# Two of eight channel groups of a deformable convolution sampled by dense matmuls, in the first image only

**Trace summary.** How to read it: one execution, slowest core, us unless ns; L and a number is a source line. 1 busy time by engine, 2 the same in 40 slices (tenths; PEclk the granted TensorE clock), 3 DMA queues, 4 the chain that set the end, 5 groups by cost and what they waited for, 6 DMA issues and landing times.

```text
span 24481.4 us, 129340 instructions
## 1 busy us (share of the span) xinstructions
PE 7952.7 (32%) x25976; PEld 5000.3 (20%) x25976; DVE 13209.2 (54%) x15067; ACT 3845.7 (16%) x7997; POOL 17612.5 (72%) x18468
## 2 busy tenths in 40 slices
PE   3001133431424224342334414253143422423044
PEld 2001121211312112121222212121131211311022
DVE  5434554458634675347743486445863467533554
ACT  1000000114001230003201141011300123000224
POOL 4777777777777777777777777777777777777720
PEclk6555566665756657665666656666576666655566
DMA  2222222232222322232222322223222222222211
GB/s 83 66 73 80 65 80 78 81 94 78 81 78 85 89 82 79 76 92 79 83 79 79 97 73 82 78 82 93 83 76 80 87 86 80 70 65 77 70 54 39
DMA packets 1047115, 1917.08 MB, mean 78 GB/s; under 512 B 326129, under 2 KB 532209, under 8 KB 1046642
## 3 DMA queue, kind: packets, MB, share of 16 engines
q0 software_dynamic: 591360, 1213.34, 18.4%
q1 hardware_dynamic: 455282, 699.16, 8.6%
HBM read 1587.18 MB, written 324.01 MB: 78 GB/s over the span
## 4 chain that ended last, share of the span: by engine, by line
POOL 71%; issue 24%; PE 2%; DVE 1%; DMA 0%; ACT 0%; POOLq 0%; SPq 0%; ACTq 0%; DVEq 0%
POOL gath L661 71%; PE psP L891 1%; PE psF L891 1%; PE psM L891 0%; DMA big<-in_embT,r 0%; PE psO L891 0%; DVE gath L1333 0%; DVE r L1199 0%; DVE big L1191 0%; DVE m L1196 0%; ACT R L712 0%; DVE samp L1542 0%; PE psM L957 0%; POOLq L658 0%; PE psO L1022 0%
## 5 line engine op out<-in xcount | busy, mean ns | idle before, releaser
L661 POOL DMA_INDIRECT gath<-table,win x18432 | 17582.1, 954 | 5835.0 <-issue 5835.0
L1535 DVE TENSOR_TENSOR gath<-gath,psW 128x4608 f32<-128x4608 f32 x512 | 2532.0, 4945 | 6183.8 <-DMA gath<-table,win 6183.8
L1542 DVE TENSOR_REDUCE samp<-gath 128x128 f32<-128x4608 f32 x512 | 4062.5, 7935 | 3.2
L806 ACT ACTIVATE psP<-big,nb,x1c 128x512 f32<-128x512 f32 x1792 | 1386.5, 774 | 1858.4 <-DVE dn L1333 1790.8
L879 ACT ACTIVATE sT<-psS 128x256 f32<-128x256 f32 x256 | 98.1, 383 | 10010.3 <-PE psS L1104 10010.3
L1333 DVE CUSTOM_DVE_ANT_0 psP<-psP,big 128x512 f32<-128x512 f32 x1792 | 1245.7, 700 | 643.2 <-ACT psP L806 577.1
L1104 PE MATMUL psS<-cst,samp 128*128 128x128 f32 x512 | 143.6, 373 | 3896.1 <-DVE samp L1542 3895.8
L891 PE MATMUL psF<-w_in,stg 128*128 128x256 f32 x4352 | 1281.5, 462 | 276.6 <-ACT stg L843 247.0
L891 PE MATMUL psP<-wx,R 128*128 128x512 f32 (+1 forms) x2048 | 1117.9, 683 | 171.6 <-ACT R L712 126.1
L891 PEld LDWEIGHTS psF<-w_in,stg 128*128 128x128 f32 x4352 | 1016.3, 238 | 548.6 <-issue 314.6
L891 PE MATMUL psM<-big 128*128 128x128 f32 x7168 | 1019.5, 310 | 147.4 <-DVE big L1218 147.4
(11 more groups left out here) (191 smaller groups left out, 13852.8 us busy)
## 6 DMA issues: line engine op xcount, KB each, us to landing
gath<-table,win POOLq DMA_INDIRECT x18432
xp<-x SPq DMA_DIRECT2D x384, 512.0 KB, 4.1
table<-R SPq DMA_DIRECT2D x238, 512.0 KB, 2.9
x<-xp SPq DMA_DIRECT2D x128, 512.0 KB, 2.9
R<-in_xT SPq DMA_DIRECT2D x112, 512.0 KB, 5.2
sampling<-wx SPq DMA_DIRECT2D x64, 720.0 KB, 3.6
win<-sampling SPq DMA_DIRECT2D x256, 180.0 KB, 2.4
xr<-in_xT SPq DMA_DIRECT2D x256, 128.0 KB
```

The source lines that it names most:

```text
L661: pool.indirect_dma_start(gath[:, slot, k, :], None, table[:, :], bass.IndirectOffsetOnAxis(ap=win[:, slot, k:k + 1].bitcast(U32), axis=0))\
L806: act.activation(wide[:, j % 2, :] if last else psP[:, j % 2, :], x02[:, 0, j * width:(j + 1) * width], ACT.Exp, bias=nb[:, 2, at(s * QT + ...
L1535: dve.tensor_tensor(quads, quads, wps[:, 4 * j * HK:4 * (j + 1) * HK].unsqueeze(2) .broadcast_to([P, HK * 4, GC]), ALU.mult).then_inc(S["c ...
L1542: return dve.tensor_reduce(samp[:, j * P:(j + 1) * P].rearrange("p (g c) -> p g c", g=G // 2), gath[:, slot, j * HK:(j + 1) * HK, :].rearr ...
```

**Starting point.**

| quantity | value |
|---|---|
| time, median of 2 runs | 24487.65 us (24487.45 to 24487.85) |
| profiled execution | 24483.22 us, its span 24481.4 us |
| GpSimd busy | 17612.5 us, 72% |
| VectorE busy | 13209.2 us, 54% |
| TensorE matmul busy | 7952.7 us, 32% |
| ScalarE busy | 3845.7 us, 16% |
| granted TensorE clock, mean | 0.627 |
| gathers | 18432, 954 ns each |
| chain that ended last | POOL 71%, issue 24%, PE 2% |

**Task.**

```python
def _L0_conv_ref(inputs, ...):          # G, K2 = 8, 9; GC = 32
    x_proj = inputs @ w_in + b_in
    x1 = gelu(layernorm(depthwise_conv_3x3(inputs) + dw_bias))
    offset = (x1 @ w_off + b_off).reshape(B, H, W, G, K2, 2)
    mask = softmax((x1 @ w_mask + b_mask).reshape(B, H, W, G, K2), axis=-1)
    px, py = pixel + kernel position + offset
    # each group: 9 points, each a bilinear mix of 4 pixels of the padded x_proj
    samp = _bilinear_gather(xg, px, py, Hp, Wp)
    out = jnp.sum(samp * mask[..., None], axis=4)
    return out @ w_out + b_out
x = x + _L0_conv_ref(_gn(x), ...)       # then codebook, linear attention, gate
```

**Modification.** In the first image, points 0 to 7 of groups 0 and 1 (DG, KD = 2, 8) are no longer gathered; 56 gathers per tile remain. For the 16 points, ln_e also stores positions and mask weights (dense_d). Per tile TensorE spreads them by selection matmuls, VectorE picks and reduces them to per-partition scalars, and ScalarE builds hat weights over rows (Ld) and columns (Rd). TensorE multiplies the two in eight halves into psP, ScalarE evicts each into Sd, and after every two halves TensorE contracts Sd with the image (Td) over 32 column pairs, 32 matmuls into psO. VectorE adds psO to the transposed sums before the output projection. The front: statistics start before the other constants are waited for, the normalisation is issued a chunk at a time between table entries, the depthwise convolution in nine pieces, and the squares of the codebook (codes) after the table.

```diff
+DG, KD = 2, 8
+NE = GK - DG * KD
+UNITS = 2 * DG
+HALVES = 2 * UNITS
+BLKS = 4
...
                             if k == 0:
-                                do("sum_a", n, par, half, part, first // 2 - SPLIT * part + i)
+                                if dense:
+                                    do("dense", n, par, half)
+                                do("sum_a", n, par, half, part, first // 2 - SPLIT * part + i, dense)
...
-                    for k in range(GK):
+                    points = range(GK)
+                    if dense:
+                        points = [*range(DG * K2, GK), *(g * K2 + KD for g in range(DG))]
+                    for e, k in enumerate(points):
                         pool.indirect_dma_start(
-                            gath[:, slot, k, :], None, table[:, :],
+                            gath[:, slot, e, :], None, table[:, :],
...
+            def dense(n, slot, half):                              # ScalarE
+                def build(v):
+                    h, g, i = v // 2 // DG, v // 2 % DG, v % 2
+                    act.wait_ge(S["d_scal"], n + 1)
+                    act.wait_ge(S["d_out"], n * (2 * HALVES) + 2 * (v - 1)) if v >= 2 else None
+                    hold(act)
+                    rows = [((2 * h + i) % 2) * 8 + (2 * h + i) // 2 * 4 + b for b in range(BLKS)]
+                    for b, r in enumerate(rows):
+                        act.activation(Ld[:, i, b, :], dconst("rowy"), ACT.Abs, scale=-1.0, bias=scal[:, r, DG + g:DG + g + 1])
+                        ins = act.activation(Rd[:, i, b, :], dconst("rowx"), ACT.Abs, scale=-1.0, bias=scal[:, r, g:g + 1])
+                    ins.then_inc(S["d_abs"], 1)
+                    act.wait_ge(S["d_abs"], n * HALVES + (v + 1))
+                    hold(act)
+                    for b, r in enumerate(rows):
+                        act.activation(Ld[:, i, b, :], Ld[:, i, b, :], ACT.Relu,
+                                       scale=scal[:, r, 3 * DG + g:3 * DG + g + 1], bias=scal[:, r, 2 * DG + g:2 * DG + g + 1])
+                    act.activation(Rd[:, i, :, :], Rd[:, i, :, :], ACT.Relu, scale=-1.0, bias=1.0).then_inc(S["d_built"], 1)
+                def evacuate(v):
+                    i = v % 2
+                    act.wait_ge(S["d_out"], n * (2 * HALVES) + 2 * (v + 1))
+                    if i == 0 and v:
+                        act.wait_ge(S["d_con"], n * UNITS + v // 2)
+                    hold(act)
+                    to = Sd[:, i * 32:(i + 1) * 32, :].rearrange("p (b q a) x -> p q b (a x)", q=2, a=4)
+                    for q in range(2):
+                        ins = act.activation(to[:, q, :, :], psP[:, q, :].rearrange("p (b n) -> p b n", b=BLKS), ACT.Copy)
+                    ins.then_inc(S["d_ev"], 1)
+                act.wait_ge(S["dc_ld"], 16)
+                build(0)
+                for v in range(HALVES):
+                    if v + 1 < HALVES:
+                        build(v + 1)
+                    evacuate(v)
...
+            def dense(n, slot, half):                              # TensorE
+                for quad in range(4):
...
+                    for b in range(BLKS):
+                        o = (quad // 2 * BLKS + b) * NV
+                        ins = mm(psP[:, quad % 2, o:o + NV], sel[r, b * P:(b + 1) * P], vin[r, slot, :])
+                    ins.then_inc(S["d_rows"], 1)
+                for v in range(HALVES):
+                    h, g, i = v // 2 // DG, v // 2 % DG, v % 2
+                    pe.wait_ge(S["d_built"], n * HALVES + (v + 1))
+                    if v:
+                        pe.wait_ge(S["d_ev"], n * HALVES + v)
+                    for q in range(2):
+                        r = slice(q * 64, q * 64 + 64)
+                        for b in range(BLKS):
+                            ins = mm(psP[:, q, b * P:(b + 1) * P], Ld[r, i, b, :], Rd[r, i, b, :])
+                        ins.then_inc(S["d_out"], 1)
+                    if i == 0:
+                        continue
+                    pe.wait_ge(S["d_ev"], n * HALVES + (v + 1))
+                    for x in range(32):
+                        ins = mm(psO[g * GC:(g + 1) * GC, h * 64:(h + 1) * 64], Td[:, g, x, :], Sd[:, :, x], x == 0, x == 31)
+                    ins.then_inc(S["d_con"], 1)
...
+            def dense(n, slot, half):                              # VectorE
...
+                dve.wait_ge(S["d_rows"], n * 4 + 12)
+                hold(dve)
+                dve.tensor_tensor(picked.rearrange("p (b m k) -> p b m k", b=2, k=KD),
+                                  psP[:, :, 0:8 * NV].rearrange("p b (m k) -> p b m k", k=KD),
+                                  dconst("rowk").unsqueeze(1).unsqueeze(1).broadcast_to([P, 2, 8 * 4 * DG, KD]), ALU.mult)\
+                    .then_inc(S["d_pick"], 1)
...
+                dve.tensor_reduce(scal[:, :, :].rearrange("p b m -> p (b m)"),
+                                  picked.rearrange("p (m k) -> p m k", k=KD), AX.X, ALU.add).then_inc(S["d_scal"], 1)
...
+            def tail(n, b, tile, dense=False):                     # VectorE
+                if dense:
+                    dve.wait_ge(S["sT_ready"], n + 1)
+                    dve.wait_ge(S["d_con"], (n + 1) * UNITS)
+                    hold(dve)
+                    dve.tensor_tensor(sT[0:DG * GC, 0, :], psO[0:DG * GC, 0:P], sT[0:DG * GC, 0, :], ALU.add)\
+                        .then_inc(S["d_add"], 1)
...
             def tail(n, b, tile, dense=False):                     # TensorE
                 pe.wait_ge(S["sT_ready"], n + 1)
+                if dense:
+                    pe.wait_ge(S["d_add"], n + 2)
...
-                do("first_apply")
-                pieces = [("ln_" + k, 0, 0, True) for k in "abcde"]
-                pieces += [("offsets_in", n, n, 0) for n in range(2)] + [("weights_up", 0, 0, 0)]
+                for c in range(2):
+                    do("first_apply", c)
+                pieces = [("ln_a", 0, 0, True, k) for k in range(K2)]
+                pieces += [("ln_" + k, 0, 0, True) for k in "bcd"] + [("ln_e", 0, 0, True, True)]
+                pieces += [("offsets_in", n, n, 0, True) for n in range(2)] + [("weights_up", 0, 0, 0, True)]
                 pieces += [()] * (len(pieces) % 2)
                 for e, piece in enumerate(pieces):
-                    table(0, e, e // 2, e % 2, 0, first=True)
+                    if e + 2 < CHUNKS:
+                        do("first_apply", e + 2)
+                    table(0, e, e // 2, e % 2, 0, first=True, applied=min(CHUNKS, e + 2))
                     if piece:
                         do(*piece)
```

More of the change, by code:

```diff
@@ L37 @@
 NW = GK + 4 * GK
+DG, KD = 2, 8
+NV = 4 * DG * KD
+NE = GK - DG * KD
+NORMAL = NE - DG
+UNITS = 2 * DG
+HALVES = 2 * UNITS
+BLKS = 4
+FAR = 1e4
 TILES = N // P
@@ L84, in constants, with dense_constants @@
     return c
+DCOLS = {}
+_at = 0
+for _name, _n in (("rowy", P), ("rowx", P), ("rowk", KD), ("sel", BLKS * P)):
+    DCOLS[_name] = slice(_at, _at + _n)
+    _at += _n
+NDENSE = _at
+def dense_constants():
+    c = np.zeros((P, NDENSE), np.float32)
+    p = np.arange(P)
+    tok, half, k = p // 16, p // KD % 2, p % KD
+    col = np.arange(P)[None]
+    c[:, DCOLS["rowy"]] = np.where(col // H == half[:, None], col % H + 1, FAR)
+    c[:, DCOLS["rowx"]] = np.where(col // 32 == tok[:, None] % 4, 2 * (col % 32) + half[:, None] + 1, FAR)
+    c[:, DCOLS["rowk"]] = np.arange(KD)[None] == k[:, None]
+    col = np.arange(BLKS * P)[None]
+    c[:, DCOLS["sel"]] = p[:, None] % 32 == col // P * 8 + col % P // 16
+    return c
 class Steps:
@@ L283, in do, with steps @@
                     w[name](*a)
-            def steps(b, first, count, beside, sampling, image_end=False, last=False, peel=False):
+            def steps(b, first, count, beside, sampling, image_end=False, last=False, peel=False, dense=False):
                 def pair(i, final):
@@ L297, in tile @@
                             if k == 0:
-                                do("sum_a", n, par, half, part, first // 2 - SPLIT * part + i)
+                                if dense:
+                                    do("dense", n, par, half)
+                                do("sum_a", n, par, half, part, first // 2 - SPLIT * part + i, dense)
                             elif k == 1:
-                                do("sum_b", n, par)
+                                do("sum_b", n, par, dense)
                             elif k == 2:
-                                do("sum_c", n, par)
+                                do("sum_c", n, par, dense)
                                 if not (final and image_end and last):
-                                    do("offsets_in", n + 2, par, half + 1)
+                                    do("offsets_in", n + 2, par, half + 1, dense and not (final and image_end))
                             else:
-                                do("tail", n, b, first + s)
+                                do("tail", n, b, first + s, dense)
```

(159 more changed lines are left out.)

84 lines of the change are left out of this document (60 added, 24 removed).

**After the run.** The kernel after the change takes 24749.15 us (median of 2 runs, 24742.36 to 24755.93) against 24487.65 us before: a ratio of 1.01 with a 95% interval from 1.0084 to 1.0117, so about 260 us or 1% slower. The profiled execution took 24755.93 us, its span 24753.9 us. The forecast was 25,090 us, about 600 us more, with a range from 24,600 to 25,700; the result lies near the lower end of that range.

The account below looks back on a forecast made before the run. GpSimd's gathers were taken to bound the first image, but the added serial chain to outweigh dropping them: 570 us lost in offsets tiles and about 70 in table tiles, with the front about 600 more: 25,090 us, range 24,600 to 25,700.

Parts of the forecast that it names:

- the gain of the gathers: First image: dropping 16 gathers per tile, 512 in all at 1.24 us, saves 635 us if nothing else becomes longer.
- the front: Before the first tile: finer ordering should bring the first gather some 30 us forward.
- the chain runs after the work beside the tile: First-image tiles: ScalarE/TensorE work is not hidden, since VectorE reaches the next tile only past the contraction.
- tiles with an offsets chunk: 15 first-image tiles with 42 us of offsets beside them take about 130 us against 92: 570 us lost.
- the chain with its start and tail: ScalarE/TensorE work per first-image tile, from selecting to output projection: 89 us, perhaps 80 if the clock rises.
- the start: Head of each first-image tile's dense work: some 10 us of selecting and starting.
- the periods: Contraction, matmuls, eviction, building and eviction interlock: about 18 us for two halves, 73 us for four such rounds.
- the tail: End of each first-image tile: 6 us for the addition and output projection.
- The contraction itself: TensorE, every two halves: 32 matmuls of 64 columns, by half of 427 ns, about 7.5 us.
- ScalarE's building: Each of eight halves: twelve 128x128 operations at about 0.29 us (205 to 383 ns) and one of 128x512.
- the table tiles: 8 first-image tiles with four table entries (14 us) lose about 70 us; the other 9 between 90 less and level.
- a faster TensorE: If matmuls take half as long: chain near 62 us, bare cycle 70, about 24,520 us, not slower.

**Why the prediction had the direction right and the size wrong.**

The main cause of the outcome: in the first image a tile is no longer paced by GpSimd's gathers but by a serial cycle, the work beside the tile and then the chain of the dense points, and that cycle, 118 us on the average where an offsets chunk lies beside, is longer than the 90 us of 72 gathers. It is shown from both sides. With the chain left out and 56 gathers kept, the kernel took 23,877 us, 2.5% less than before; with the chain kept and all 72 gathers put back it took 24,756 us, the same as the changed kernel's 24,749. And with the chain itself made shorter, by leaving out three quarters of its contraction, the kernel took 24,249 us, 500 less than the changed one. So the 512 dropped gathers, worth some 610 us with the front, buy nothing beside a chain that costs 870. The result, 1% slower, fell in the case "within 2%", which had a chance of 0.35; 0.62 had gone to more than 2% slower.

**That the gain of the gathers is 512 x 1.24 us if nothing else gets longer: nearly right.** Without the chain, tiles fell to 69 to 75 us, and beside the kernel with the finer front alone, 24,460 us, dropping the gathers gave 583 of the 635 us.

**That the front brings some 30 us: right.** Alone it took the kernel from 24,492 to 24,460 us.

**That the chain runs after the work beside the tile and not under it: right.** With only the convolution of the chunk, 12 us of VectorE, moved under the chain, the kernel became 165 us faster, 11 us for each of the 15 chunks.

**That tiles with an offsets chunk take about 130 us against 92, 570 us lost over 15: the step that failed, by size.** They took 118 us on the average, and 14 of them lost 363 us; the fifteenth chunk lies beside tile 0, which lost nothing: its sums were copied at 310.7 us, and at 311.6 with the finer front alone. The 42 us of the chunk were as forecast; the term that was mis-sized is the chain with its start and tail, 89 us in the forecast. It measured 77: in the tile that has nothing beside it the whole cycle was 76.7 us, and in a tile with a chunk the pieces are 4.8 us of tail, 42.2 of offsets, 2.6 of picking and reducing and 69.4 from the first building to the end of the last contraction. The rows of the last two (the first picking, the first building, the last three contractions):

```profile
477.30 1.22 DVE L1760 TENSOR_TENSOR R<-psP,big 128x1024 f32<-128x1024 f32 x1
...
480.01 0.40 ACT L964 ACTIVATE big<-big,R 128x128 f32<-128x128 f32 x1 [15.06 <-DVE R L1766]
...
511.76 7.23 PE L1018 MATMUL psO<-big 128*32 128x64 f32 x64 [2.72 <-ACT big L982]
...
527.53 7.23 PE L1018 MATMUL psO<-big 128*32 128x64 f32 x64 [3.80 <-ACT big L982]
...
542.15 7.23 PE L1018 MATMUL psO<-big 128*32 128x64 f32 x64 [1.26 <-ACT big L982]
```

Of the 12 us too many, 7 are the start: the forecast set 10 us for selecting and starting, but the selection matmuls run while VectorE still computes positions, so that only the 2.6 us of picking and reducing stand ahead of the building. About 4 are the periods: the forecast set four periods of two halves, 73 us, and the trace has 16.0 us from the first building to the first contraction, two periods of 15.8, one of 14.6 in which nothing is left to build, and a last contraction of 7.2. The period is shorter than 18 us since a pair of evictions took 1.06 us instead of 1.55 and the eight matmuls right behind a contraction 1.7 us instead of 3.4. The last 1 is the tail, 4.8 us instead of 6. The contraction itself measured 7.2 us; the sum used 7.5, although half of 427 ns for 32 matmuls makes 6.8.

ScalarE's building was closest: the 128x128 operations with one per-partition operand started every 0.29 us, as forecast, those with two (scale and bias) every 0.39. The Trainium skill, "ScalarE: Activation LUTs", section "What ACT_TABLE_LOAD costs", gives 280 ns + 0.833 ns per element for an ACTIVATE with one pointer operand, 93 ns more for each further one and 93 ns of overlap between neighbours; by estimate from these figures an operation on 128 elements is 387 or 480 ns long, and the trace has 392 and 482.

**That the table tiles lose 70 us and the others little: right in kind, again too much by the chain's length.** The table tiles lost 28 us; the other nine, 23 us gained. Those with statistics beside them gain little, although the bare cycle is 77 us, because VectorE there first waits for two loads per tile, 46.8 us over four tiles:

```profile
DVE fstat L1550 <- DMA R<-in_xT: 46.8, 8, 8.0
```

**What the sum lacked: 70 us come back at the start of the second image.** VectorE sums the last tile of the first image some 50 us before its chain ends, so GpSimd is already filling the buffers of the second image: when the sums of that tile are copied, 111 gathers of the second image have been issued, against 23 before the change. Its first three tiles take 79, 66 and 69 us against 104, 90 and 90. With all 72 gathers kept the three take the same 79, 66 and 69, so this is the two buffers' lead, not a fruit of the dropped gathers. The forecast had no term for it.

So the forecast's 570 + 70 - 30, about 600 us, stands against 363 + 28 - 23 - 28 - 70 = 270 from the traces and 262 by the times.

**That a faster TensorE would bring the time back to even: the condition was met only in part.** If all matmuls took half as long, a tile without work beside it was to take 70 us and the kernel about 24,520 us. The eight matmuls right behind a contraction did take 1.7 us instead of 3.1 in the clock's upper level, but the contractions, 926 of the 1,504 us that these two groups of matmuls took, stayed at 7.2 us each. So the bare tile took 76.7 us, and the gains elsewhere did not pay for the 42 us of offsets in front of the chain.

**What to carry to other kernels.**

Work moved from a bottleneck engine to idle ones must be priced as a cycle, not by their busy time: ScalarE was busy for only 40 of the 63 us of one chain, and yet the tile became longer, because VectorE stood some 49 us per tile at the chain's end with the next tile's offsets behind it. Before building such a chain, ask which engine must be free of it for the next tile to begin, and put independent work (here the convolution) inside the chain's waits rather than ahead of it. And leave the old work in once as an experiment: if the time stays, what was removed was not the limit any more.

**What the hardware showed that was not expected.**

The speed of the short matmuls hung on the long run of matmuls ahead of them. After the change the eight 64x128 matmuls took 3.09 us at the start of a tile's chain and 1.71 us right behind a contraction of 7.2 us; with the contraction cut to 2 us they took 3.09 us behind it too. The windows of one chain show the granted clock, after the change and with a quarter of the contraction (columns: stretch, its length, busy us of PE, PEld, DVE, ACT and POOL, clock, DMA share, GB/s):

```profile
1834.00:1897.00 63.00, 45.57 (x381) 43.26 (x382) 15.64 (x4) 39.97 (x108) 33.90 (x36) 0.67 0.15 41
```

```profile
1140.00:1188.00 48.00, 32.14 (x192) 29.20 (x192) 15.79 (x4) 40.10 (x108) 33.81 (x36) 0.50 0.20 54
```

Inside the first chain, two parts of the contraction at 1,861 us, and the stretch in which it ends and the eight matmuls begin:

```profile
1861.40:1864.50 3.10, 3.10 (x30) 3.10 (x31) 0.00 (x0) 2.68 (x10) 2.49 (x3) 0.50 0.26 69
1864.50:1868.40 3.90, 3.90 (x37) 3.75 (x35) 0.00 (x0) 1.66 (x4) 2.94 (x4) 0.92 0.18 53
...
1866.00:1869.00 3.00, 3.00 (x28) 2.80 (x26) 0.00 (x0) 0.16 (x1) 2.23 (x3) 1.00 0.14 44
```

The clock of 0.50, the lower of the two levels, 1.2 GHz, rose to 1.00, 2.4 GHz, during the long contraction; with the short one it stayed at 0.50 over the whole chain. The Trainium skill, "TensorE: Matmul & The Clock Gate", section "What's actually happening", has the low level as the default that sustained activity lifts; the trace agrees, with 0.50 where the contraction begins and 1.00 where it ends. Removing matmuls thus gave back a little less than was expected: with a quarter of the contraction, a pair of halves was expected to take 11.3 us, at which ScalarE would no longer wait, and it took 11.87; the difference is the 0.6 us that ScalarE still waited for the eight slower matmuls. The contraction itself, with 64 columns, hung on the clock hardly at all: the first 3.1 us at 0.50 hold 30 of its matmul records and the last 3.9 us at 0.92 hold 37, about the same 0.10 us each. What limits it instead was not tried.
